# First attention of a two-layer model: the causal mask moves from a TensorE product into VectorE's maximum, and both kinds of keys share one buffer

**Profile.** The page is one execution under the profiler, slowest core; times in us unless marked ns, Lnnn a source line. Parts: engine busy times, 40 slices in busy tenths (PEclk is TensorE's granted clock), DMA queues, the critical chain, the costliest instruction groups (busy, mean ns, idle before and its releaser), DMA issues. The chain is left out here.

```text
span 2110.4 us, 40734 instructions
## 1 busy us (share of the span) xinstructions
PE 1739.1 (82%) x11640; PEld 1253.9 (59%) x11766; DVE 1261.3 (60%) x3512; ACT 1028.4 (49%) x3653; POOL 786.7 (37%) x848
## 2 busy tenths in 40 slices
PE   3557898999999899999999998556249999779998
PEld 1325777777777677777777776433126555546665
DVE  5824666566666656665666665431646777456665
ACT  0014666656666666566666666211017777322222
POOL 1023445544555455545455543202214555200000
PEclk9978999999999999999999999757559999779999
DMA  4033212211221132123112211206200000000000
GB/s 155 0 84 75 53 38 62 71 44 37 72 67 37 45 75 56 37 56 74 45 37 67 70 39 37 81 20 225 72 5 11 11 10 5 1 1 11 11 11 10
DMA packets 79185, 101.20 MB, mean 48 GB/s; under 512 B 27493, under 2 KB 35634, under 8 KB 79002
## 3 DMA queue, kind: packets, MB, share of 16 engines
q1 hardware_dynamic: 78106, 100.28, 17.7%
q0 software_dynamic: 1024, 0.26, 0.1%
HBM read 32.96 MB, written 6.55 MB: 19 GB/s over the span
## 5 line engine op out<-in xcount | busy, mean ns | idle before, releaser
L1017 ACT ACTIVATE at_p<-at_psS,at_nm 128x256 f32<-128x256 f32 (+1 forms) x1024 | 423.5, 427 | 384.2 <-DVE at_nm L913 381.9
L797 POOL TENSOR_TENSOR at_p<-at_p,at_rz 128x512 f32<-128x512 f32 x384 | 394.0, 1042 | 190.7 <-DVE at_rz L909 190.7
L913 DVE TENSOR_REDUCE at_nm<-at_psS 128x2 f32<-128x512 f32 (+1 forms) x384 | 261.5, 681 | 96.7 <-PE at_psS L1056 65.9
L1056 PE MATMUL at_psS<-at_k,at_qT 128*128 128x256 f32 (+1 forms) x1024 | 262.2, 338 | 24.5 <-issue 12.7
L1145 PE MATMUL at_psT<-main_ident,at_p 128*128 128x128 f32 x1536 | 234.8, 275 | 36.9 <-POOL at_p L797 33.4
L1056 PE MATMUL at_psS<-at_kT,at_qT 96*128 96x256 f32 (+1 forms) x1024 | 254.0, 329 | 0.0
L1145 PEld LDWEIGHTS at_psT<-main_ident,at_p 128*128 128x128 f32 x1536 | 184.7, 141 | 80.6 <-POOL at_p L797 42.3
L1017 ACT ACTIVATION_READ_ACCUMULATOR at_p<-at_psS,at_nm 128x1 f32 x1024 | 213.8, 209 | 0.0
L1056 PEld LDWEIGHTS at_psS<-at_kT,at_qT 96*128 96x128 f32 x1024 | 177.3, 193 | 13.4
L1056 PEld LDWEIGHTS at_psS<-at_k,at_qT 128*128 128x128 f32 x1024 | 156.2, 192 | 41.1 <-issue 37.4
L2282 PE MATMUL moe_ps<-main_xT_all,moe_e_w 128*128 x320 | 149.3, 601 | 2.1 <-PEq L2337 2.1
(11 more groups left out here) (304 smaller groups left out, 3272.8 us busy)
## 6 DMA issues: line engine op xcount, KB each, us to landing
at_qT<-at_qst SPq DMA_DIRECT2D x512, 64.0 KB, 2.0
at_kT<-at_kst SPq DMA_DIRECT2D x384, 64.0 KB, 2.0
exp_w<-w SPq DMA_DIRECT2D x16, 1024.0 KB
ks_dram<-skv_kst SPq DMA_DIRECT2D x12, 256.0 KB
at_ksb<-ks_dram SPq DMA_DIRECT2D x16, 192.0 KB
main_resid<-x SPq DMA_DIRECT2D x1, 2048.0 KB
at_xT<-main_xT_all SPq DMA_DIRECT2D x8, 256.0 KB, 2.3
out<-moe_out SPq DMA_DIRECT2D x8, 256.0 KB, 2.0
```

The source lines that it names most:

```text
L797: nc.gpsimd.tensor_tensor(pv, pv, rz[:, r, 0:n_].unsqueeze(2).to_broadcast([128, n_, 512 // n_]), ALU.mult).then_inc(norm_ready, 1)
L913: nc.vector.tensor_reduce(nm[:, s % P_RING, 0:n_], psS[:, s % 3, :].rearrange("p (a k) -> p a k", a=n_), AX.X, ALU.max, negate=True).then_ ...
L1017: last = nc.scalar.activation(p[:, r, w * i:w * i + w], bank[:, w * i:w * i + w], ACT.Exp, bias=nm[:, r, i:i + 1], accum_out=z[:, r, i:i + 1])
L1056: return nc.tensor.matmul(out, lhsT, rhs, start=start, stop=stop, skip_group_check=True)
```

**Starting point.**

- time, median of 3 runs: 2112.42 us (2108.78 to 2116.92)
- span of the profiled execution: 2110.4 us
- busy over the span: TensorE 82%, VectorE 60%, ScalarE 49%, GpSimd 37%
- the loop of the first attention: from about 183 us to about 1333 us
- VectorE's reduction of one unit (L913): 681 ns, 384 times
- ScalarE's exponential of one segment (L1017): 427 ns on average, 1024 times, and 209 ns to read its sum
- ScalarE idle before the exponentials, waiting for VectorE's maximum: 381.9 us

**Computes.**

```python
def _attn(q, k, v, causal):
    scale = 1.0 / math.sqrt(q.shape[-1])
    s = jnp.einsum('bhqd,bhkd->bhqk', q, k) * scale
    if causal:
        mask = jnp.tril(jnp.ones((Tq, Tk), dtype=bool))
        s = jnp.where(mask, s, jnp.finfo(s.dtype).min)
    return jnp.einsum('bhqk,bhkd->bhqd', jax.nn.softmax(s, axis=-1), v)
...
a1 = _attn(q, k1, v1, causal=True)      # latent keys
a2 = _attn(q, ks, vs, causal=False)     # selected tokens
a3 = _attn(q, kw, vw, causal=True)      # window keys
out = g[:, 0] * a1 + g[:, 1] * a2 + g[:, 2] * a3
```

**Change tried.** The mask is no longer a product: VectorE runs one `tensor_tensor_reduce` for each segment, which adds the mask to the scores, multiplies by -1, writes that into `p` in SBUF, and gives the minimum, which is the negated maximum. ScalarE then takes exp(-p + nm) in place in `p`, and waits for each segment instead of for the unit. The bank of scores is free for TensorE when VectorE has read it, no longer when ScalarE has. The mask holds 128 columns of zeros and 128 of the triangle. `k1` and `kT` become parts of one buffer `kk` with 128 partitions, where rows 96 to 127 of the window keys are zeros, so that one product with a strided operand gives a head's scores of both kinds. VectorE takes a register for its wait in each slot, and GpSimd fills the zero rows before the loop.

```diff
@@ -41,6 +41,7 @@
     ident = np.eye(128, dtype=np.float32)
     above = (p[None, :] > p[:, None])
     mask = np.tile(np.where(above, NEG, 0.0).astype(np.float32), (1, 4))
+    mask_after = np.concatenate([np.zeros((128, 128), np.float32), mask[:, 0:128]], 1)
     s = np.arange(T)
 
     before = np.stack([(s[None, :] < (p[:, None] + 128 * t)) for t in range(2)], 1).astype(np.float32)
@@ -56,7 +57,7 @@
     rope_t = (tok / np.float32(H0)).astype(np.float32)
     return {
         "c_ident": ident,
 ...
+        "c_mask_after": mask_after,
 ...
         "c_rope_k": rope_k.astype(np.float32), "c_rope_q": rope_q, "c_rope_t": rope_t,
     }
 
@@ -478,6 +479,10 @@
 KIND = ["hi", "hi", "lo", "hi", "hi", "lo"]
 HEADS = [(0,), (1,), (0, 1), (2,), (3,), (2, 3)]
 
+SEGMENTS_OF = {"hi": 2, "lo": 4}
+SEGMENTS = sum(SEGMENTS_OF[KIND[u % 6]] for u in range(UNITS))
+FLT_MAX = 3.0e38
+
 
 PLAN = {
     0: ["tok"], 1: ["s2_01"], 3: ["krot_0"], 4: ["trq"], 5: ["krot_1", "kn_01"], 6: ["v_00", "kn_23"], 7: ["v_10", "s2_23"],
@@ -564,6 +569,12 @@
         u = u - lag + 1
         return max(u, 0) if self.mode == "second" else self.b * self.UNITS + u
 
+    def segments(self, u, of_it, lag=0):
+
+        u -= lag
+        n = of_it + sum(SEGMENTS_OF[KIND[v % 6]] for v in range(u)) - sum(SEGMENTS_OF[KIND[v % 6]] for v in range(u, 0))
+        return max(n, 0) if self.mode == "second" else self.b * SEGMENTS + n
+
     def stage(self, s, lag):
 
         if s >= lag:
@@ -581,7 +592,7 @@
 
 
 def phase_attend0(nc, sem, io, g):
-    resid, ident, ident_b = g["resid"], g["ident"], g["ident_b"]
+    resid, ident = g["resid"], g["ident"]
     w_q, w_val = g["w_q"], g["w_val"]
     with ExitStack() as stack:
         ph = Phase(nc, stack, "at0")
@@ -589,7 +600,6 @@
         w_k = g["at0"].at["w_k"]
         w_out = g["at0"].at["w_out"]
         mask = g["at0"].at["mask"]
-        mask_b = ph.sb("mask_b", [128, 512], BF16)
         rope_q = g["at0"].at["rope_q"]
         rope_k = g["at0"].at["rope_k"]
         rope_t = g["at0"].at["rope_t"]
@@ -610,12 +620,13 @@
         k1tok = ph.sb("k1tok", [128, 2, 128])
         krt = ph.sb("krt", [128, 2, 2, ROPE])
         nqT = ph.sb("nqT", [QL, T])
-        k1 = ph.sb("k1", [128, T])
         val = ph.sb("val", [128, 2, 2, 512])
         qst = ph.sb("qst", [128, 4, 4, T])
         kst = ph.sb("kst", [128, 3, 4, T])
         qT = ph.sb("qT", [128, 4, 4, T])
-        kT = ph.sb("kT", [D0, 4, 4, T])
+        kk = ph.sb("kk", [128, 1 + 16, T])
+        k1 = kk[:, 0, :]
+        kT = kk[0:D0, 1:17, :].rearrange("p (j g) t -> p j g t", j=4)
         rc = ph.sb("rc", [128, 2, 512])
         rsn = ph.sb("rsn", [128, 2, 512])
         ksb = ph.sb("ksb", [D0, 4, 4, KEEP])
@@ -646,7 +657,7 @@
         def S(n):
             return sem("at0_" + n)
 
-        mask_ready, xTv_loaded = S("mask_ready"), S("xTv_loaded")
+        xTv_loaded = S("xTv_loaded")
         loaded = g["at0"].loaded
         const, xT_loaded, sel_loaded, vsd_loaded = S("const"), S("xT_loaded"), S("sel_loaded"), S("vsd_loaded")
         scores_full, max_ready, exp_ready, recip_ready, norm_ready, pT_full = (S(n) for n in (
@@ -763,6 +774,8 @@
                 nc.gpsimd.memset(k1tok[:, :, 0:NOPE], 0.0).then_inc(const, 1)
                 nc.gpsimd.memset(vsd[:], 0.0).then_inc(const, 1)
                 pool.wait_ge(const, 3)
+                nc.gpsimd.memset(kk[D0:128, 1:17, :], 0.0).then_inc(const, 1)
+                pool.wait_ge(const, 4)
 
                 def body(t):
                     for s in range(SLOTS):
@@ -801,8 +814,7 @@
             @block.vector
             def _(dve):
                 dve.wait_ge(loaded, 16 * 7)
-                nc.vector.tensor_copy(mask_b[:], mask[:]).then_inc(mask_ready, 1)
-                dve.wait_ge(const, 3)
+                dve.wait_ge(const, 4)
 
                 def task(n, t):
                     if n == "tok":
@@ -837,7 +849,7 @@
                         bank = misc(n, t, dve)
                         if t.attends:
                             dve.wait_ge(scores_full, t.unit(UNITS - 1))
-                        nc.vector.tensor_scalar(k1[:], bank[:, 0:T], g["kv_scale"][:], None, ALU.mult).then_inc(k1_ready, 1)
+                        nc.vector.tensor_scalar(k1, bank[:, 0:T], g["kv_scale"][:], None, ALU.mult).then_inc(k1_ready, 1)
                     if n[:4] == "s2t_":
                         i = int(n[-1])
                         bank = misc(n, t, dve).rearrange("p (h s) -> p h s", s=KEEP)
@@ -909,9 +921,13 @@
                             nc.vector.reciprocal(rz[:, r, 0:n_], z[:, r, 0:n_]).then_inc(recip_ready, 1)
                         if t.attends and s < UNITS:
                             n_ = 2 if KIND[s % 6] == "hi" else 4
-                            dve.wait_ge(scores_full, t.unit(s))
-                            nc.vector.tensor_reduce(nm[:, s % P_RING, 0:n_], psS[:, s % 3, :].rearrange("p (a k) -> p a k", a=n_), AX.X,
-                                                    ALU.max, negate=True).then_inc(max_ready, 1)
+                            w = 512 // n_
+                            settled = t.unit(s) if t.mode == "second" else count_in_register(dve, t.unit(s))
+                            settle(dve, loaded)
+                            dve.wait_ge(scores_full, settled)
+                            for i in range(n_):
+                                nc.vector.tensor_tensor_reduce(p[:, s % P_RING, w * i:w * i + w], psS[:, s % 3, w * i:w * i + w],
+                                                               mask[:, 256 - w:256], -1.0, FLT_MAX, ALU.add, ALU.min, nm[:, s % P_RING, i:i + 1]).then_inc(max_ready, 1)
                         if t.projects and s == 2:
                             task("tok", t)
                         for n in t.tasks(s):
@@ -939,7 +955,7 @@
             @block.scalar
             def _(act):
                 act.wait_ge(loaded, 16 * 7)
-                act.wait_ge(const, 3)
+                act.wait_ge(const, 4)
 
                 def task(n, t):
                     if n == "tok":
@@ -1008,14 +1024,14 @@
                 def body(t):
                     for s in range(SLOTS):
                         if t.attends and s < UNITS:
-                            r, bank = s % P_RING, psS[:, s % 3, :]
+                            r = s % P_RING
                             n_ = 2 if KIND[s % 6] == "hi" else 4
                             w = 512 // n_
-                            act.wait_ge(max_ready, t.unit(s))
-                            act.wait_ge(pT_full, t.unit(s, P_RING))
                             for i in range(n_):
-                                last = nc.scalar.activation(p[:, r, w * i:w * i + w], bank[:, w * i:w * i + w], ACT.Exp,
-                                                            bias=nm[:, r, i:i + 1], accum_out=z[:, r, i:i + 1])
+                                act.wait_ge(max_ready, t.segments(s, i + 1))
+                                seg = p[:, r, w * i:w * i + w]
+                                last = nc.scalar.activation(seg, seg, ACT.Exp,
+                                                            bias=nm[:, r, i:i + 1], scale=-1.0, accum_out=z[:, r, i:i + 1])
                             last.then_inc(exp_ready, 1)
                         for n in t.tasks(s):
                             task(n, t)
@@ -1049,8 +1065,7 @@
             @block.tensor
             def _(pe):
                 pe.wait_ge(loaded, 16 * 7)
-                pe.wait_ge(const, 3)
-                pe.wait_ge(mask_ready, 1)
+                pe.wait_ge(const, 4)
 
                 def mm(out, lhsT, rhs, start=True, stop=True):
                     return nc.tensor.matmul(out, lhsT, rhs, start=start, stop=stop, skip_group_check=True)
@@ -1123,17 +1138,15 @@
                         pe.wait_ge(k1_ready, t.b + 1)
                     if u % 12 == 0:
                         pe.wait_ge(qk_loaded[u // 12], 16 * OWN_DMAS * (t.b + 1))
-                    pe.wait_ge(exp_ready, t.unit(u, 3))
+                    pe.wait_ge(max_ready, t.segments(u, SEGMENTS_OF[KIND[u % 6 - 3]], 3))
                     if KIND[u % 6] == "hi":
                         (j,) = HEADS[u % 6]
-                        mm(bank[:, 0:256], qT[:, j, k, 128:256], k1[:], True, False)
-                        mm(bank[:, 256:512], qT[0:D0, j, k, 128:256], kT[:, j, k, :], False, False)
-                        last = mm(bank.rearrange("p (a x) -> p a x", a=2)[:, :, 128:256], ident_b[:], mask_b[:, 0:256], False, True)
+                        head = 1 + 4 * j + k
+                        last = mm(bank, qT[:, j, k, 128:256], kk[:, 0:head + 1:head, :])
                     else:
                         for i, j in enumerate(HEADS[u % 6]):
-                            mm(bank[:, 256 * i:256 * i + 128], qT[:, j, k, 0:128], k1[:, 0:128], i == 0, False)
-                            mm(bank[:, 256 * i + 128:256 * i + 256], qT[0:D0, j, k, 0:128], kT[:, j, k, 0:128], False, False)
```

(11 more changed lines are left out.)

**Estimate beforehand.** The prediction took TensorE's order of work, nearly full in the first attention, as the bound. Its terms, -56 for mask products, +15 for VectorE holding TensorE back and +4 for the memset, gave -37 us: 2,075 us, range 2,048 to 2,118.

**After the run.** New time over old: 1.0109, so slower.

| | before | after |
|---|---|---|
| time, median | 2110.6 us (2106.53 to 2116.92, 4 runs) | 2132.58 us (2131.33 to 2134.41, 4 runs) |
| span of the profiled execution | 2110.4 us | 2131.4 us |
| one turn of the loop, mean of 14 | 72.21 us | 73.69 us |

The changed kernel is slower: ratio 1.0109, 95% interval 1.0089 to 1.0128. The forecast was 2,075 us, faster. A turn is counted from TensorE's first weight load for the scores of slot 0 to the next such load. 14 turns at +1.48 us are 21 us, as much as the difference between the spans. (The loop also starts 3.8 us later, and its first turn and the code behind it take about that much less.)

The account below looks back on a forecast made before the run.

Parts of the forecast that it names:

- its way to the slower side: VectorE, first attention: new operation costs about 300 ns more in each of 1,024 pieces, VectorE bounds loop, about 2,150 us; slower 0.13.
- TensorE sets the pace, so its 56 us of mask products come off the time: First attention: TensorE's order of work sets the pace; removing mask products saves 0.11 or 0.22 us per unit, 56 us.
- VectorE's pieces: VectorE, first attention: two or four pieces replace one 681 ns reduction, adding 277 or 455 ns per unit, 129 us of work.
- The term of 15 us for VectorE holding TensorE back in the slots with rotations: Slots with rotations, where VectorE already has 2.5 us or more per slot: it delays TensorE, adding 15 us.
- The memset: Before the loop: the larger memset, 8 times the 524 ns one, delays every engine once by about 4 us.
- Joined products worth nothing: TensorE's score products: joining two removes weight loads that already run beside the products, so nothing is counted.

**Why the prediction was wrong.**

**Main cause.** The prediction said 37 us less; the kernel took 22 us more (2132.6 against 2110.6 us), because the loop's code grew: on VectorE from 184 to 313 instructions and on ScalarE from 277 to 303, and from then on both were fetched again at each return of the loop, about 3 us from the branch to the next instruction instead of 0.3. The kernel before with nothing but inert waits added, up to 312 instructions on VectorE, took 2142.7 us against 2110.8, +32 us, with the same 3 us behind the branch. With one vector operation per unit (233 instructions, no stall) the masked kernel took 2107.8 us, and 2124.5 us with its length put back. So 17 of the 25 us that the changed kernel lies above the masked one without a stall are the length of VectorE's loop. The stall hits TensorE because the first operation of a turn, the copy of `xT`, feeds TensorE's second task, and behind the wait TensorE's clock can fall to its lower level (1.2 of 2.4 GHz). In the kernel with inert waits, eleven turns have a wait of about 1.9 us for `xT` and then the lower level, and reach slot 2 3.7 us or more later than before, so wait and clock have about equal parts; two turns with a wait of 0.8 and 1.0 us kept the higher level and reach it 1.1 and 1.3 us later. In the changed kernel 8 of 14 turns have a stretch at the lower level near their start. The prediction had no term for the fetch. It priced VectorE by busy time, and named as its way to the slower side an operation that takes 300 ns more than its neighbours; the stall has nothing to do with the operation's duration.

**"TensorE sets the pace, so its 56 us of mask products come off the time": wrong.** TensorE was 92% busy, yet the end of each turn was set by a chain: work up to slot 16, ScalarE's copy of the plain queries, 17.7 us in which SyncE issues 28 transfers, 1.55 us to the next turn's scores. The profile before showed it in two lines that the prediction didn't weigh, SyncE's queue waiting for `at_qst`, and 9.9 us of TensorE waiting for `at_kT`, 13 times: short, but in every turn, at the place that ends it. What was saved in the seven slots after 16 turned into a longer wait there, 28.3 us instead of 9.9 in the masked kernel with one vector operation per unit, and in eight of its 14 turns TensorE then ran at the lower level of its clock at the turn's start, which took back 0.6 of 1.1 us per turn. With two query projections moved from slots 15 and 16 to slots 11 and 12, so that the transfers start earlier, the kernel before took 2077.0 us and the masked kernel with one vector operation per unit 2063.0 us: the mask's removal was worth 14 us there and 3 us, which isn't clear of noise, without the move. The changed kernel with the same move took 2096.3 us, still 19 us above the kernel before with it, so these transfers hide a gain but do not make the change slower.

**The size of the gain, once both are out of the way: 14 us, not 56.** The mask products hold the array for 0.11 and 0.22 us per unit, as the prediction read them: 16 x 0.11 + 8 x 0.22 = 3.5 us per turn. In the pair of kernels with early projections the turn fell by 70.27 - 68.58 = 1.69 us, 24 us over 14 turns; the memset ahead of the loop takes back about 4 us, and some 7 us are lost behind the first attention, in code that is the same in both, for which no run shows a reason. TensorE's busy time per turn fell from 951.79 x 70.27 / 1000 = 66.9 us to 907.42 x 68.58 / 1000 = 62.2 us, but its idle time rose from 3.4 to 6.3 us. The waits that grew in 1000 us are those for GpSimd's scaling (12.9 to 23.6 us), for VectorE's scaled probabilities of the selected tokens (17.3 to 23.9) and for ScalarE's `p2T` (6.3 to 13.5). A TensorE that has less to do waits for engines that have as much as before.

**VectorE's pieces: mis-sized, on the high side.** The prediction took 277 and 455 ns more per unit, 129 us in all. The durations were near the estimate (416 and 285 ns, against 479 and 284), but pieces in a row overlap: two pieces of 256 columns start 0.35 us apart, and four of 128 columns 0.21 us apart, so a unit takes about 0.76 us with two pieces and 0.92 us with four, where the reduction took 0.68. Busy time rose by 4.0 us per turn, from 45.87 to 49.85, 56 us over 14 turns. The read of the accumulator (83 ns) runs beside the next piece. The term of 15 us for VectorE holding TensorE back in the slots with rotations has its size by luck and its place wrong: TensorE's wait for VectorE's scaled probabilities of the selected tokens grew by 12.2 us in 13 turns (20.2 to 32.4), but that is from slot 12 to slot 15, which took 2.37 us more per turn and holds one rotation of eight. From slot 16 to slot 20, with four of them, the changed kernel took 11.6 us where the kernel before took 12.2. Half of those 2.37 us go with the clock: the ten turns with TensorE at the lower level there took 12.0 us from slot 12 to slot 15, the four others 10.4, and the kernel before 9.2. The pieces were not put into the kernel before by themselves, so this loss isn't taken apart by a run of its own.

**The memset: right.** It took 3.5 us and moved the first copy of the phase from 145.2 to 148.85 us. **Joined products worth nothing: right.** Alone, with the memset, they gave 2109.1 us against 2110.8, inside the measurement's uncertainty.

**What to carry to other kernels.**

Count the instructions of a loop on each engine, not only their time: splitting one operation into two or four pieces, each with its own read and wait, can bring a loop to a length at which its code is fetched again in every turn, and the bill comes at the branch, on the first operation of the turn. In the profile it is an "issue" wait in front of that operation and bytes on the instruction queue that the kernel before didn't have.

A wait of TensorE for a transfer that is short but occurs once in every turn marks what sets the turn. Find what releases its first issue, and count only the savings that lie ahead of that point. And look at the granted clock behind a wait that grew: here it took back 0.6 of 1.1 us per turn.

**What the hardware showed that was not expected.**

- A return to the loop's head cost 2.8 to 3.2 us on VectorE with loops of 311, 312 and 313 instructions, and 0.3 us with 184 and 233. On ScalarE it cost 3.1 to 3.4 us with 303 instructions and about 0.25 us with 253 and 277. Counted this way, as the trace records them and with the reads of accumulators, length alone sorts all these loops: 277 and less were kept, 303 and more fetched again. No loop between the two was run, and the position of a loop in the code was not varied by itself.
- Each loop that was fetched again brought about 5 transfers of instructions per turn: 67 in 1000 us where VectorE's alone was, 133 where ScalarE's was, too.
- A start of a turn at the lower level of TensorE's clock has a price of its own. In the masked kernel with one vector operation per unit, turns that began with TensorE at the lower level took 72.0 to 72.1 us (one 73.0) and those that began at the higher level 71.0 to 71.1 us, both behind waits of 2.1 us or more.
- The joint operation of mask, scaling and minimum took 416 ns for 256 columns, 285 ns for 128 and 683 ns for 512, the last no more than the plain reduction of 512 columns (681 ns).
